# Recurrence layer: both fractions of second visits summed on TensorE, PSUM banks shared out anew, gates read in three groups

### What does this kernel compute?

```python
def step(carry, kv_t):
    p, q, o = carry
    kt, vt = kv_t
    no = jnp.maximum(o, u + kt)
    A = jnp.exp(o - no)
    Bw = jnp.exp(u + kt - no)
    y = (A * p + Bw * vt) / (A * q + Bw)
    no2 = jnp.maximum(w + o, kt)
    A2 = jnp.exp(w + o - no2)
    B2 = jnp.exp(kt - no2)
    return ((A2 * p + B2 * vt, A2 * q + B2, no2), y)
...
real_w = -jnp.exp(w_decay)
x_fwd = wkv_scan(real_w, u, k, v)
x_bwd = jnp.flip(wkv_scan(real_w, u, jnp.flip(k, 1), jnp.flip(v, 1)), 1)
x_bi = 0.5 * (x_fwd + x_bwd)
h = jax.nn.sigmoid(r) * x_bi
mu = jnp.mean(h, axis=-1, keepdims=True)
var = jnp.var(h, axis=-1, keepdims=True)
h = (h - mu) * jax.lax.rsqrt(var + LN_EPS) * ln_g + ln_b
out = jnp.einsum('btc,dc->btd', h, Wo)
```

### What does the change do?

On second visits the DVE instruction `fractions` is gone. TensorE makes both parts in a new PSUM tile `frac_ps` of two banks: a matmul of `past` with a diagonal of the factor (`past_diag`) and one of `own` with the identity, accumulated, for each part (which = 0 lower, 1 upper). ACT takes its Ln from there, DVE its division. The diagonals are made once on DVE, the identity is one more DMA. Because PSUM has eight banks, the keys, values and gates have 3 banks for 4, and statistics and results share 3 for 4, with new waits. divide, join, gating and the store of h of a second visit come one iteration earlier; h has 9 slots for 10. Gates are made singly between fractions and read in groups of 3, 3 and 2 for 4 and 4. Near the end of pair 0 the group-norm statistics are mixed earlier and ACT's normalise of the next input stands behind exps and both inversions.

```diff
-    BANKS = 4
-
-    SLOTS = STEPS + 2
+    BANKS = 3
+    GATE_PRODUCTS = {6: (0, 1), 7: (2,), 8: (3,), 9: (4, 5), 10: (6,), 11: (7,)}
+    GATE_READS = {8: (0, 1, 2), 10: (3, 4, 5), 12: (6, 7)}
+
+    SLOTS = STEPS + 1
...
         job_ps = ps("job_ps", [P, BANKS, 512])
-        stat_ps = ps("stat_ps", [P, 2, 512])
-        out_ps = ps("out_ps", [P, 2, 512])
+        frac_ps = ps("frac_ps", [P, 2, 512])
+        final_ps = ps("final_ps", [P, 3, 512])
+        small_ps = final_ps[:, 0, 0:2 * TILES]
...
+        def final_bank(i, b, n):
+
+            return final_ps[:, (5 * (i * STEPS + b) + n) % 3, :]
...
+            sp.dma_start(ident[:, :], par["ident"]).then_inc(par_in, 16)
...
             def invert(i, u):
                 below = ratio[:, u % 3, 0, :]
-                act.wait_ge(fraction, i * UNITS + u + 1)
-                act.activation(below, below, ACT.Ln).then_inc(inverse, 1)
+                if second(u):
+                    act.wait_ge(frac_made, fractions_made(i, u, 0))
+                    act.wait_ge(folded, i * folds(UNITS) + folds(u - 3) + 1)
+                    act.activation(below, frac_ps[:, 0, :], ACT.Ln).then_inc(inverse, 1)
...
-                        if v >= 0:
-                            t, r = divmod(v, 2 * STEPS)
-                            if r in (STEPS, STEPS + STEPS // 2):
-                                half = STEPS // 2
-                                gates(i, t, range(0, half) if r == STEPS else range(half, STEPS))
-                    if 1 <= v <= UNITS:
+                    if 1 <= v <= UNITS and not second(v - 1):
                         invert(i, v - 1)
+                    if 0 <= v < UNITS and second(v):
+                        invert(i, v)
+                        t, r = divmod(v, 2 * STEPS)
+                        if r in GATE_READS:
+                            gates(i, t, GATE_READS[r])
+                    if v == UNITS - 1 and i + 1 < pairs:
+                        normalise(i + 1)
...
-                pe.wait_ge(out_ready, i * BLOCKS + max(m - 1, 0))
-                channels(out_ps[:, m % 2, :], wo, t, lambda s: h_again[:, b % 2, s, :]).then_inc(out_made, 1)
+                if t == 0:
+                    pe.wait_ge(out_ready, i * BLOCKS + b * TILES)
+                elif t == 1:
+                    pe.wait_ge(squared, i * 2 * STEPS + 2 * b + 2)
+                else:
+                    pe.wait_ge(var_ready, i * 2 * STEPS + 2 * b + 1)
+                channels(final_bank(i, b, 2 + t), wo, t, lambda s: h_again[:, b % 2, s, :]).then_inc(out_made, 1)
...
-                    pe.wait_ge(var_ready, i * 2 * STEPS + 2 * b)
...
+                if i * STEPS + b:
+                    pe.wait_ge(out_ready, i * BLOCKS + (b - 1) * TILES + which + 1)
...
+            def fractions(i, u):
+                t, s, d, c = unit(u)
+                first = i == 0 and seconds(u) == 0
+                image, last = second_ahead_of(i, u) if not first else (0, 0)
+                for which in range(2):
+                    pe.wait_ge(sums, i * 4 * UNITS + 4 * u + 3 + which)
+                    if first:
+                        pe.wait_ge(diagonals, 1)
+                    elif which == 0:
+                        pe.wait_ge(inverse, image * 2 * UNITS + 2 * last + 1)
+                    else:
+                        pe.wait_ge(folded, image * folds(UNITS) + folds(last) + 1)
+                    pe.matmul(frac_ps[:, which, :], past_diag[:, t, :], past[:, d, which, :], start=True, stop=False)
+                    pe.matmul(frac_ps[:, which, :], ident[:, :], own[:, u % 3, which, BODY[d]], start=False, stop=True)\
+                        .then_inc(frac_made, 1)
...
-                    for n in {6: (0, 1), 7: (2, 3), 9: (4, 5), 10: (6, 7)}.get(r, ()):
-                        product(i, gate_job(t, n), wr, t, GATES[n])
+                    if v == AHEAD and i + 1 < pairs:
+                        gn.mix_stats(pe, i + 1, small_ps)
                     if before is not None and v < FINAL_UNITS:
                         final(before, v)
                     if i == pairs - 1 and v >= EARLY:
                         final(i, v - EARLY)
+                    if second(v):
+                        fractions(i, v)
+                    for n in GATE_PRODUCTS.get(r, ()):
+                        product(i, gate_job(t, n), wr, t, GATES[n])
...
+                if second(u):
+                    dve.wait_ge(inverse, i * 2 * UNITS + 2 * u + 2)
+                    dve.wait_ge(frac_made, fractions_made(i, u, 1))
+                    dve.tensor_tensor(over, frac_ps[:, 1, :], ratio[:, u % 3, 0, :], ALU.mult).then_inc(folded, 1)
+                    return
...
                     past_scan(i, u, 0)
-                    if u >= 2:
+                    if u >= 2 and not second(u - 2):
                         divide(i, u - 2)
+                    if u >= 1 and second(u - 1):
+                        divide(i, u - 1)
                     past_scan(i, u, 1)
-                    if u >= 2:
-                        join(i, u - 2)
-                    fractions(i, u)
-                    if u >= 2:
-                        gating(i, u - 2)
+                    if u >= 1:
+                        join(i, u - 1)
+                    if not second(u):
+                        fractions(i, u)
+                    if u >= 1:
+                        gating(i, u - 1)
```

81 lines of the change are left out of this document (46 added, 35 removed).

### What does the profiler show before the change?

How to read it: one execution, slowest core, us unless ns; L and a number is a source line. 1 busy time by engine, 2 the same in 40 slices (tenths; PEclk the granted TensorE clock), 3 DMA queues, 4 the chain that set the end, 5 groups by cost and what they waited for, 6 DMA issues and landing times. The chain is left out here.

```text
span 2693.8 us, 62835 instructions; the slowest of 8 cores (2668.4 to 2693.8 us)
## 1 busy us (share of the span) xinstructions
PE 1993.1 (74%) x26252; PEld 1429.2 (53%) x26252; DVE 2107.2 (78%) x4484; ACT 1626.9 (60%) x2493; POOL 401.4 (15%) x915
## 2 busy tenths in 40 slices
PE   3899999999999999558584646444676563875765
PEld 2899999999999855357272211121211121255553
DVE  5888989999999347564844999998999999665554
ACT  4988999999999422144340666555657565525432
POOL 2443444444444100010000000000000000000000
PEclk9889999999999989788686867776888786988777
DMA  8766666666666512530445000121121214760135
GB/s 271 235 218 224 235 235 237 237 238 237 235 237 235 183 63 94 163 101 1 152 165 177 0 22 13 59 77 52 35 71 66 75 50 147 250 190 1 59 129 164
DMA packets 117163, 379.84 MB, mean 141 GB/s; under 512 B 10256, under 2 KB 23184, under 8 KB 114064
## 3 DMA queue, kind: packets, MB, share of 16 engines
q1 hardware_dynamic: 109968, 363.24, 40.2%
q10 hardware_dynamic: 6912, 12.59, 1.2%
HBM read 312.44 MB, written 63.36 MB: 140 GB/s over the span
## 5 line engine op out<-in xcount | busy, mean ns | idle before, releaser
L273 ACT ACTIVATE stat_patches<-stat_patches,stat_shift,stat_rstd 128x384 f32<-128x384 f32 x1024 | 635.3, 692 | 88.0 <-POOL stat_shift L259 87.7
L412 DVE BATCH_NORM_STATS2 stat_raw<-stat_patches 64x6 f32<-64x384 f32 x1024 | 489.6, 535 | 24.5 <-DMA stat_patches<-patches 24.4
L302 PE MATMUL stat_conv_ps<-stat_patches,held 128*64 128x64 f32 x12288 | 420.8, 226 | 7.8 <-ACT stat_patches L273 4.0
L302 PEld LDWEIGHTS stat_conv_ps<-stat_patches,held 128*64 128x64 f32 x12288 | 391.0, 141 | 13.3 <-ACT stat_patches L273 5.0
L319 PE MATMUL stat_gram_ps<-stat_y 128*128 128x129 f32 x2048 | 301.5, 291 | 0.0
L319 PEld LDWEIGHTS stat_gram_ps<-stat_y 128*128 128x128 f32 x2048 | 252.0, 193 | 17.7
L1468 ACT ACTIVATE wkv_own<-wkv_gap,wkv_col 128x512 f32<-128x512 f32 x96 | 69.2, 721 | 264.5 <-DVE wkv_gap L1711 259.0
L279 ACT ACTIVATE stat_y<-stat_conv_ps 128x384 f32<-128x384 f32 x256 | 218.3, 853 | 12.4 <-PE stat_conv_ps L302 11.8
L446 DVE COPY stat_y<-stat_conv_ps 128x384 f32<-128x384 f32 x256 | 211.1, 825 | 7.4 <-PE stat_conv_ps L302 7.4
L257 POOL TENSOR_TENSOR stat_rstd<-stat_var,stat_half 128x8 f32<-128x8 f32 x128 | 213.2, 1665 | 10.7
L1733 DVE TENSOR_TENSOR_SCAN wkv_past<-wkv_own,wkv_past,wkv_gap 128x512 f32<-128x512 f32 x168 | 214.6, 1278 | 0.0
(11 more groups left out here) (269 smaller groups left out, 4063.8 us busy)
## 6 DMA issues: line engine op xcount, KB each, us to landing
stat_patches<-patches SPq DMA_DIRECT2D x256, 768.0 KB, 4.6
f_again<-after SPq DMA_DIRECT2D x24, 768.0 KB, 5.7
held<-after SPq DMA_DIRECT2D x20, 768.0 KB, 8.6
after<-wkv_h ACTq DMA_DIRECT2D x48, 256.0 KB, 2.0
wkv_h_again<-after SPq DMA_DIRECT2D x16, 768.0 KB, 5.9
after<-f_again SPq DMA_DIRECT2D x12, 768.0 KB, 5.6
out<-f_again SPq DMA_DIRECT2D x12, 768.0 KB, 6.5
held<-L_toeplitz SPq DMA_DIRECT2D x1, 6144.0 KB, 24.6
```

What stands on the lines that cost most here:

```text
L273: ins = act.activation(at, at, ACT.Relu, bias=shift[:, n // 2 % 2, k:k + 1], scale=rstd[:, n // 2 % 2, k:k + 1])
L302: ins = pe.matmul(conv_ps[64 * image:64 * image + 64, b % BANKS, PATCHES * c:PATCHES * (c + 1)], toeplitz[:, CHUNK * (s % CHUNKS) + GROUP ...
L412: ins = dve.bn_stats(raw[:, s % 2, image * JOBS + g, :], patches[0:64, s % BUFFERS, image, GROUP * g:GROUP * (g + 1), :].rearrange("p c n ...
```

### How fast was the old version?

| | us |
|---|---|
| median of 3 runs | 2687.63 (2686.43 to 2689.42) |
| profiled execution | 2695.63 |
| its span, slowest core (0) | 2693.8 |
| spans of the other cores | 2668.4 to 2687.1 |
| DVE busy / PE busy / ACT busy, whole span | 2107.2 / 1993.1 / 1626.9 |
| recurrence layer in the span | some 1458 to 2345 |

### What was expected?

VectorE was taken to bound the recurrence layer. From 2695.6 us profiled, -57 - 6 - 3 + 3 + 13 = -50 gave 2645.6; with the profiled run 8 us above the median, the forecast was 2638 us, own range 2623 to 2660.

### Did it help?

The edit saved 1.6% of the run time.

| | before | after |
|---|---|---|
| median of the runs beside each other, us | 2687.03 (2684.05 to 2689.42, 4 runs) | 2643.18 (2642.76 to 2649.1, 4 runs) |
| ratio | | 0.984, 95% interval 0.9825 to 0.986 |
| profiled execution, us | 2695.63 | 2643.25 (span 2641.4, core 3) |
| granted clock of a core over its span | 0.86 to 0.87 | 0.90 to 0.91 |

The change gains 43.9 us where 49.6 were forecast (2638.0), inside the forecast's own range. All times of several runs given here leave out executions in which one die ran at a lower clock than the other.

A forecast was written before the change was run, and what follows sets the result against it.

The forecast's parts named there:

- fractions of second visits: Recurrence layer: 48 DVE fraction instructions removed at 1.19 us each, 57 us gained.
- small additions: Division reading PSUM, making the three diagonals and loading the identity: together 3 us added.
- stalls (gate groups, PE's queue): Second visits: late gate reads on ACT and PE's in-order queue add 13 us, between 4 and 30.
- turn: From pair 0 to pair 1: both inversions precede normalise, gaining 6 us, between 4 and 7.5.
- last outputs: After the loop: first statistic some 1.7 us earlier per block, gaining 3 us, between 0 and 5.
- rivals 1 to 3: PE: clock not rising (2665, chance 0.11); PE eating the gain (about 2731, 0.05); all cores' clock cut (2651, 0.03).
- rows 12 and 2: Trace evidence against PE's clock staying low: grant 0.56 then 1.00 under full work, 0.88 in the busier pair 1 window.
- Rival 3: All cores' PEs busy together, clock cut to 0.81: 13 us on top in pair 1, 2651 us; chance 0.03.
- (a): Gate groups of three: ACT late for own_value around position 8, 0.9 us at six places, 5 us.
- (b): PE's in-order queue, three banks for four: fractions delayed 1 us at eight units, 8 us.
- PE's busy time: Sign to look for on TensorE: busy time up by 165 us or less.
- the lost gap: Sign at the turn between pairs: DVE's 6.90 us gap is gone.

The follow-up runs named there:

- e6: Changed kernel with VectorE also working out second visits' fractions at their old place (46 of 48, output unread): 2677.0 us.
- e3: Changed kernel with second visits' two carry copies issued between join and gating: 2639.4 us, ratio 0.9826 to the kernel before.
- e7: Changed kernel with each fraction made by one product, the identity product left out (own term missing): 2633.2 us.
- e8: Changed kernel with each fraction made twice by TensorE, four slots more per second visit, same result: 2750.6 us.
- e11: Changed kernel with fractions ahead of the last outputs on TensorE and carry copies between join and gating: 2629.2 us, ratio 0.979 to the kernel before.
- e4: Changed kernel with ScalarE again normalising the next pair's input ahead of its last inversion: 2647.4 us, ratio 0.9854 to the kernel before.
- the control: The changed kernel itself run once more beside its variants, without an edit: 2646.4 us, ratio 0.985 to the kernel before.
- e1: Changed kernel with the first output's h and input loads ahead of the 3072 KB hand-over load: 2635.2 us, ratio 0.9804 to the kernel before.
- e2: Changed kernel with TensorE's fractions ahead of the last outputs' statistic at positions 44 to 47 of the last pair: 2641.3 us.

### Why was the prediction right, and where it was not?

The terms of its sum against what the stretches show. To compare, two things are taken out of the table: 48 x 1.08 us (22 in each pair's stretch, 2 at the turn, 2 in the last one), and one division, join and gating (1.9 us by the pitches 0.58, 0.70 and 0.61) that moved from the turn into pair 0 and from the last outputs into pair 1.

| term | forecast | measured |
|---|---|---|
| fractions of second visits | -57 | -51.8 |
| small additions | +3 | -0.3 (first stretch; diagonals and PSUM reads are within the stalls) |
| stalls (gate groups, PE's queue) | +13 | +5.4 (pair 0: 3.7, pair 1: 1.7) |
| turn | -6 | -6.7 |
| last outputs | -3 | +9.7 |
| sum | -50 | -43.7 (-43.9 without rounding) |

**The fractions.** The mechanism was right, the term mis-sized by 5 us. The step that failed is "so 1.19 is what goes when one is taken away": the instruction's own pitch was taken for the gain, while its removal lets gating meet join's latency. e6 puts the instruction back and restores 7.92 us, e3 fills the gap. The Trainium skill (Perfetto Trace Analysis, section DVE / Act Engine Instruction) says that the next instruction may start to fetch when the one before has finished executing, while the recorded end and the semaphore come only when the write is acknowledged. The trace agrees: join's record ends 0.66 us after its start and gating starts 0.04 us later, an independent instruction starts 0.08 us before that end.

**PE and its clock.** Right for this kernel. It was the main risk (rivals 1 to 3), and the argument from rows 12 and 2, that the grant rises with the work, held: 0.79 over the layer before, 0.90 after. e7 (0.86) and e8 (0.93) show it in both directions, and e8 shows that 10 to 12 slots per unit do set the pitch. Rival 3, all cores' PEs busy together and their clock cut, did not set the time: in the changed kernel PE is busy for 99 to 100 of 100 us on all eight cores at 500 to 600 us, and the grant is 1.00 on each. But the prediction's sentence that the trace's dense windows show no such cut read too few of them. In the profile it read, core 0 is granted 0.81 at 160 to 180 us with PE busy all the time, and e11 has 0.81 for 93 us on core 0 in the last outputs, with slots of 1.05 us. That is the level that the rule of the Trainium skill named there (TensorE: Matmul & The Clock Gate, section Seeing it yourself) gives, 13/16 of the clock; the traces agree with the level and with the 1.06 us that the prediction estimated from it for a slot, but they show it on two cores of a die at a time and not on all four, in five of the fourteen profiles, and not at 500 to 600 us, where PE is as full. So not every value between 0.50 and 1.00 is a mean over those two. In the changed kernel's profile the level appears only outside the layer, for 15 us at a time. That rival 3 did not come true is therefore partly luck: it was ruled out by one window of one core.

**Stalls.** 5.4 us in place of 13, near the low end of 4 to 30; e6 and e7 give 7.2 and 6.8 by other ways. The place of (a) was right (own_value at position 8, 0.86 to 1.1 us against the 0.9 taken), its cause only in part: by e7 it hangs on the fractions' arrival at ScalarE as well. Of (b), 1 us at eight units, little is seen: over both pairs 0.5 to 1.3 us on a core, at two to four units.

**The turn.** Right in size: 10.7 us to the second top scan where 10 to 12 were given, 6.7 gained for 6. By e4 the queue order that the prediction named is 4.5 of these; where the other 2.2 come from was not tried.

**The last outputs.** Wrong, with the wrong sign, and the largest error (12.7 us). The step is "With the five products in three banks the third result no longer waits for DVE and the first statistic starts some 1.7 us earlier". The third result indeed no longer waits for DVE. The first statistic does not start sooner for it, since now it waits for its h block to land, 6.8 to 9.6 us in all on the four cores looked at (timeline of PE, answers to the earlier trace rows):

```profile
2277.99 1.13 PE L1659 MATMUL wkv_final_ps<-wkv_h_again,wkv_ones 128*128 128x512 f32 x2 [2.46 <-DMA wkv_h_again<-after]
...
2285.90 1.13 PE L1617 MATMUL wkv_final_ps<-wkv_h_again,wkv_wo 128*128 128x512 f32 x2
```

From the second block's first statistic to the last block's it takes 69.9 us where it took 69.8 (mean of the cores; 69.1 in the control), so the 3 us of this term did not come. The prediction's own reserve, that the input lands late already, was the better half of its sentence.

The loss lies ahead of that, between the last top_gap and the second block's first statistic: 27.4 us after the change for 22.3 before, and 18.2 if the 4.1 us of moved and removed instructions are taken off; 15.9 in e1 and 18.3 in e2. What the prediction left out are two queues. The last gate product moved from position 10 to position 11 behind the fractions, the 3072 KB load waits for it, and the h load stands behind that one in SyncE's queue; and the first statistic, which had always waited for that h, now has the fractions behind it. The prediction itself had named PE's in-order queue as the thin place and then looked for it only at the gates and at the keys and values.

The three errors (+5, -11, +13 us) largely cancel, so that 2638 lies 5 us from 2643; the closeness is partly luck. Of the signs to look for, L1739's counterpart (48 instead of 96), 36 table loads, PE's busy time (+129 us), the clock, the wait of 1 us at position 8 and the lost gap came as told; the pitch came as 6.84 for 6.7.

### What carries over to other kernels?

When work is handed from a full engine to an in-order queue, list for every place what stands ahead of it in that queue and what this waits for: a wait of 28.6 us that cost nothing became one of 8.7 us that cost 7. Issuing the load first removed it; putting the urgent products first removed it too, but only while the load was a few us late, since a second in-order queue (ScalarE's) waited for the same data. An instruction taken out of a dependent chain gives its pitch less the latency that it was hiding; the small instructions nearby can hide it again. And a load issued right behind a large one on the same queue lands late by most of the large one's time (13.3 us for 5.4), so what is awaited first goes first. And one dense window at the full clock does not show that all are: look at every core and stage.

### What was not expected of the hardware?

- On DVE a 128x512 fp32 instruction that reads its neighbour's result starts 0.70 us after it, one that does not 0.58.
- The granted clock follows PE's load closely in the whole layer (0.79, 0.86, 0.90, 0.93 on core 3 for the kernel before, one product each, the changed kernel, products twice), and where products are made twice PE's ten slots took 8.59 us, the 0.86 us each of the full clock.
- While the hand-over load and the loads behind it are under way, the DMA engines are full and the clock falls with PE's idleness, and the products that follow start slowly (2.08 us for the first slot of the statistic, which takes 1.02 to 1.13 at a grant of 1.00). Window of the changed kernel, columns as in the earlier trace rows, the last two being DMA share and GB/s:

```profile
2195.00:2203.00 8.00, 0.00 (x0) 0.00 (x0) 7.96 (x13) 5.04 (x8) 0.00 (x0) 0.68 1.01 388
```

- A third level of the granted clock, 0.81, appears on two cores of a die for up to 96 us at a time, in five of fourteen profiles, in every one of the four layers. What brings it on was not tried.
